# The a tiles of a graph layer multiplied in the last stage, and product batches spread over 237 groups

## The diff under test

The product batches' pace falls from 2.12 to 2.02 one-hot products a group, so that the last product stands in group 237 and not 226, and some of the groups whose steps are loaded row by row move with it. The x tiles for the a tiles are loaded by 15 DMAs, one to a group from three groups after the last product, to where the a tiles lay. The a tiles are multiplied in the last stage: one piece before the last fold is awaited, the others after the maxima have been mended, into three places of four tiles in PSUM. The bias comes as one more matmul of a tile, of ones by three bf16 parts of the bias (prepared once, by eight VectorE instructions), and VectorE adds the gathered maxima straight from PSUM.

```diff
-DIRECT_GROUPS = (35, 69, 98, 130, 162, 194, 226)
+DIRECT_GROUPS = (34, 66, 98, 130, 162, 194, 226)
-ACT_GROUPS = (47, 91, 133, 175, 221)
+ACT_GROUPS = (46, 89, 133, 174, 217)
-PACE = ((400, 2.12),)
+PACE = ((400, 2.02),)
-A_ROUND = 2
...
-    A_FROM = LAST_HOT[-1] + 5
-    A_AT = {A_FROM + i: list(range(A_ROUND * i, min(A_ROUND * (i + 1), NT))) for i in range(-(-NT // A_ROUND))}
+    XT_FROM = LAST_HOT[-1] + 3
+    XT_AT = {XT_FROM + j: j for j in range(len(TAIL))}
+    A_PLACE = [4 * ((2 - j) % 3) for j in range(len(TAIL))]
...
-        a_sb = shared[:, 0:NT * D].rearrange("p (t d) -> p t d", d=D)
-        xt_late = shared[:, NT * D:(NT + 2 * CHUNK) * D].rearrange("p (j k n) -> p j k n", k=KC, n=P)
+        summed = shared[:, 0:NT * D].rearrange("p (t d) -> p t d", d=D)
+        xt_late = shared[:, 0:NT * D].rearrange("p (t k n) -> p t k n", k=KC, n=P)
+        high, middle, bias_parts, ones_b = hot[:, 0, 0:D], hot[:, 1, 0:D], hot[:, 2, 0:D], hot[:, 3, 0:P]
...
-        acc = ps("acc", [P, ROUND, D])
+        banks_6 = ps("banks_6", [P, 2 * ROUND, D])
+        acc = banks_6[:, 0:ROUND, :]
-        ps_a = [ps(f"ps_a{i}", [P, 2, D]) for i in range(3)]
+        ps_a = [banks_6[:, ROUND + 2 * i:ROUND + 2 * i + 2, :] for i in range(3)]
...
             for g in range(NG):
-                if g == A_FROM - 2:
+                if g in XT_AT:
+                    t, n, _ = TAIL[XT_AT[g]]
                     sp.wait_ge(s_hotused, PRODUCTS * NT)
-                    for t in range(2 * CHUNK):
-                        load_tile(t)
+                    sp.dma_start(summed[:, t:t + n, :],
+                                 xt[t:t + n].rearrange("t p k n -> p t (k n)")).then_inc(s_at[XT_AT[g]], 16)
...
-                if g - 1 in A_AT:
-                    for t in A_AT[g - 1]:
-                        if t + 2 * CHUNK < NT:
-                            load_tile(t + 2 * CHUNK)
...
-                for t in A_AT.get(g, []):
-                    pe.wait_ge(s_at[t % (2 * CHUNK)], 16 * (t // (2 * CHUNK) + 1))
-                    if t == 0:
-                        pe.wait_ge(s_far, 2 * PRODUCTS)
-                    if t >= 2:
-                        pe.wait_ge(s_aev, t - 1)
+
+            def a_tiles(j):
+                t0, n, _ = TAIL[j]
+                pe.wait_ge(s_at[j], 16)
+                if j >= 3:
+                    pe.wait_ge(s_taken, j - 2)
+                for i in range(n):
+                    to = banks_6[:, A_PLACE[j] + i, :]
+                    pe.matmul(to, ones_b, bias_parts, start=True, stop=False)
                     for k in range(KC):
-                        mm = pe.matmul(ps_a[t % 2][:, 0, :], xt_late[:, t % (2 * CHUNK), k, :], theta_sb[:, k, :],
-                                       start=(k == 0), stop=(k == KC - 1))
+                        mm = pe.matmul(to, xt_late[:, t0 + i, k, :], theta_sb[:, k, :], start=False, stop=(k == KC - 1))
                     mm.then_inc(s_amm, 1)
+            pe.wait_ge(s_parts, 8)
+            pe.wait_ge(s_far, 2 * PRODUCTS)
+            a_tiles(0)
             pe.wait_ge(s_cbe, EARLY)
             pe.wait_ge(s_fold, STEPS)
...
             mm.then_inc(s_carry, 1)
+
+            pe.wait_ge(s_copied, COPIED // 2)
+            for j in range(1, len(TAIL)):
+                a_tiles(j)
...
-                for t in A_AT.get(g, []):
-                    dve.wait_ge(s_amm, t + 1)
-                    nc.vector.scalar_tensor_tensor(a_sb[:, t, :], ps_a[t % 2][:, 0, :], 1.0, bias[:], ALU.mult,
-                                                   ALU.add).then_inc(s_aev, 1)
...
-            dve.wait_ge(s_aev, NT)
             for j, (t, n, slot) in enumerate(TAIL):
-                y, z = a_sb[:, t:t + n, :], hist[:, slot:slot + n, :]
+                y, z = summed[:, t:t + n, :], hist[:, slot:slot + n, :]
                 dve.wait_ge(s_max[j], 16 * n)
-                nc.vector.scalar_tensor_tensor(y, rows[:, slot:slot + n, :], 1.0, y, ALU.mult,
+                dve.wait_ge(s_amm, NORMALISED[j])
+                nc.vector.scalar_tensor_tensor(y, rows[:, slot:slot + n, :], 1.0,
+                                               banks_6[:, A_PLACE[j]:A_PLACE[j] + n, :], ALU.mult,
                                                ALU.add).then_inc(s_taken, 1)
```

More of the change, by code:

```diff
@@ L129, in build @@
     assert (NT - 1) % X_TILES == 0 and EMPTIED < NG and max(X_AT) < NG
-    assert ENDS_AT < NG and max(A_AT) < NG and max(CONVERTED_AT) < LATE and max(SIGN_AT) < EDGES_AT
+    assert ENDS_AT < NG and max(CONVERTED_AT) < LATE and max(SIGN_AT) < EDGES_AT
     GATHERED = [k for k in range(STEPS) if k not in EARLY_OF and k not in PRODUCT_OF and k not in DIRECT_OF
@@ L151, in build @@
                              default=None))
+    XT_AT = {XT_FROM + j: j for j in range(len(TAIL))}
+    A_PLACE = [4 * ((2 - j) % 3) for j in range(len(TAIL))]
+    assert max(XT_AT) < NG
     NORMALISED = [sum(n for _, n, _ in TAIL[:j + 1]) for j in range(len(TAIL))]
@@ L183, in build @@
         split = shared[:].bitcast(BF16).rearrange("p (s t d) -> p s t d", s=SPLITS, d=D)
-        a_sb = shared[:, 0:NT * D].rearrange("p (t d) -> p t d", d=D)
-        xt_late = shared[:, NT * D:(NT + 2 * CHUNK) * D].rearrange("p (j k n) -> p j k n", k=KC, n=P)
-        assert (NT + 2 * CHUNK) * D <= NT * D * SPLITS // 2
+        summed = shared[:, 0:NT * D].rearrange("p (t d) -> p t d", d=D)
+        xt_late = shared[:, 0:NT * D].rearrange("p (t k n) -> p t k n", k=KC, n=P)
         work = sb("work", [P, 4 * D + max(4 * D, HOT * AT_ONCE * P // 2)])
@@ L190, in build @@
         hot = work[:, 4 * D:4 * D + HOT * AT_ONCE * P // 2].bitcast(BF16).rearrange("p (i e) -> p i e", i=HOT)
-        assert KC * AT_ONCE * P <= 4 * D
+        high, middle, bias_parts, ones_b = hot[:, 0, 0:D], hot[:, 1, 0:D], hot[:, 2, 0:D], hot[:, 3, 0:P]
+        assert KC * AT_ONCE * P <= 4 * D and D <= AT_ONCE * P and HOT >= 4
         batch = sb("batch", [P, AT_ONCE * (D + 2 * P)])
@@ L330, in build @@
         s_ends = sem("last_edges_ready")
-        s_at = [sem(f"xt_tile_loaded{i}") for i in range(2 * CHUNK)]
+        s_parts = sem("bias_parts_made")
+        s_at = [sem(f"xt_tiles_loaded{j}") for j in range(len(TAIL))]
         s_amm = sem("a_tile_in_psum")
-        s_aev = sem("a_tile_evacuated")
         s_pad = sem("short_tile_cleared")
@@ L364, in _ @@
             xt_flat = xt_sb.rearrange("p j k n -> p j (k n)")
-            late_flat = xt_late.rearrange("p j k n -> p j (k n)")
             table = b_table.rearrange("(c j p) d -> c p j d", j=CHUNK, p=P)
@@ L418, in _ @@
             by_load = x[0:(NT - 1) * P].rearrange("(c t p) d -> c p t d", p=P, t=X_TILES)
[L420 to L424, removed]
             for g in range(NG):
@@ L967, in _ @@
                     nc.vector.memset(fix[:], -FLT_MAX).then_inc(s_cleared, 1)
+                if g == XT_FROM:
+                    dve.wait_ge(s_hotused, PRODUCTS * NT)
+                    nc.vector.memset(ones_b, 1.0).then_inc(s_parts, 1)
+                    nc.vector.memset(bias_parts, 0.0).then_inc(s_parts, 1)
+                    nc.vector.tensor_copy(high, bias[:]).then_inc(s_parts, 1)
+                    dve.wait_ge(s_parts, 3)
+                    nc.vector.tensor_copy(bias_parts[0:1, :], high[0:1, :]).then_inc(s_parts, 1)
+                    nc.vector.scalar_tensor_tensor(bias[:], high, -1.0, bias[:], ALU.mult, ALU.add).then_inc(s_parts, 1)
+                    dve.wait_ge(s_parts, 5)
+                    nc.vector.tensor_copy(middle, bias[:]).then_inc(s_parts, 1)
+                    dve.wait_ge(s_parts, 6)
+                    nc.vector.tensor_copy(bias_parts[32:33, :], middle[32:33, :]).then_inc(s_parts, 1)
+                    nc.vector.scalar_tensor_tensor(bias_parts[64:65, :], middle[64:65, :], -1.0, bias[64:65, :], ALU.mult,
+                                                   ALU.add).then_inc(s_parts, 1)
                 if g == EMPTIED:
```

## What the kernel has to compute

```python
x_src, x_dst = x[src], x[dst]                        # x is 6250 x 256; 100000 edges, sorted by dst
theta_x = (x_dst - x_src) @ theta_w.T + theta_b
phi_x = x_src @ phi_w.T + phi_b
e = relu(theta_x + phi_x)
out = segment_max(e, dst, num_segments=6250)
out = where(isfinite(out), out, 0.0)
return layernorm(x + out)                            # over the 256 features, no scale or shift
```

## Where the time went without the edit

| | |
|---|---|
| time, median of 3 runs | 1013.01 us (1011.88 to 1015.67) |
| profiled execution: time, span | 1013.1 us, 1011.2 us |
| PE (TensorE matmul) busy | 830.6 us, 82% |
| DVE (VectorE) busy | 696.5 us, 69% |
| POOL (GpSimd) busy | 749.6 us, 74% |
| ACT (ScalarE) busy | 420.7 us, 42% |
| granted TensorE clock, mean | 0.929 |
| chain that ended last, by engine | PE 37%, POOL 23%, DMA 16%, DVE 11%, issue 11%, ACT 2% |

### One profiled run, no edit

The page is one execution under the profiler, slowest core; times in us unless marked ns, Lnnn a source line. Parts: engine busy times, 40 slices in busy tenths (PEclk is TensorE's granted clock), DMA queues, the critical chain, the costliest instruction groups (busy, mean ns, idle before and its releaser), DMA issues.

```text
span 1011.2 us, 18234 instructions
## 1 busy us (share of the span) xinstructions
PE 830.6 (82%) x3875; PEld 438.5 (43%) x3875; DVE 696.5 (69%) x1805; ACT 420.7 (42%) x935; POOL 749.6 (74%) x788
## 2 busy tenths in 40 slices
PE   5978999999999999999999999999998946551000
PEld 5743444445454554454555454455543334440000
DVE  6755666667776766676768676767676546557798
ACT  3832344344444444443444443444432232211466
POOL 7777777777777777777777777777777777775773
PEclk9989999999999999999999999999999969975555
DMA  8965767687868777878777877777767789975465
GB/s 276 378 211 182 227 227 234 215 273 234 266 214 267 244 238 250 265 219 261 242 250 235 268 229 251 241 250 240 264 216 236 244 278 295 289 239 193 125 207 176
DMA packets 117748, 243.95 MB, mean 241 GB/s; under 512 B 20241, under 2 KB 58982, under 8 KB 117638
## 3 DMA queue, kind: packets, MB, share of 16 engines
q1 hardware_dynamic: 78244, 138.69, 37.7%
q0 software_dynamic: 37488, 102.39, 35.8%
q10 hardware_dynamic: 1906, 1.72, 0.6%
HBM read 127.30 MB, written 115.45 MB: 240 GB/s over the span
## 4 chain that ended last, share of the span: by engine, by line
PE 37%; POOL 23%; DMA 16%; DVE 11%; issue 11%; ACT 2%; ACTq 0%; DVEq 0%; SPq 0%; POOLq 0%
PE ps_a L683 32%; POOL rows L488 21%; DMA rows<-b_table,idx 12%; DVE acc L917 4%; PE ps_rows L707 2%; DMA b_table<-rows 2%; POOL rows L514 2%; DVE shared L1024 1%; PE ps_d L719 1%; DVE shared L1021 1%; DVE stats L1038 1%; ACT rows L542 1%; DVE work L865 1%; PE ps_rows L699 1%; POOL early L474 1%
## 5 line engine op out<-in xcount | busy, mean ns | idle before, releaser
L488 POOL DMA_INDIRECT rows<-b_table,idx x679 | 646.4, 952 | 207.0 <-issue 179.3
L683 PE MATMUL ps_a<-work,shared 128*128 128x512 bf16 x2940 | 661.5, 381 | 22.6 <-DVE work L865 22.3
L917 DVE SCALAR_TENSOR_TENSOR acc<-acc,reset,rows 128x256 f32<-128x256 f32 x674 | 331.5, 492 | 241.2 <-DMA rows<-b_table,idx 189.9
L683 PEld LDWEIGHTS ps_a<-work,shared 128*128 128x128 bf16 x2940 | 286.2, 98 | 365.9 <-DVE work L865 27.5
L590 ACT COPY hist<-acc 128x512 f32<-128x512 f32 x389 | 221.1, 592 | 224.7 <-DVE acc L917 222.8
L865 DVE TENSOR_SCALAR work<-batch,node 128x512 bf16<-128x512 int16 x490 | 160.1, 370 | 4.8 <-PE ps_a L683 4.7
L745 PE MATMUL ps_a<-theta_sb,shared 128*128 128x256 f32 x196 | 56.8, 444 | 39.4 <-DVE shared L973 32.4
L598 ACT ACTIVATE ps_d<-ps_d,part_up 128x391 f32<-128x391 f32 x98 | 55.2, 563 | 64.6 <-issue 61.2
L745 PEld LDWEIGHTS ps_a<-theta_sb,shared 128*128 128x128 f32 x196 | 41.4, 222 | 54.7 <-issue 41.3
L474 POOL DMA_INDIRECT early<-in_x,idx_first x51 | 51.5, 1010 | 17.1 <-issue 15.2
L514 POOL DMA_INDIRECT rows<-runmax,end_row x49 | 48.4, 987 | 16.3 <-issue 14.6
(11 more groups left out here) (133 smaller groups left out, 441.3 us busy)
## 6 DMA issues: line engine op xcount, KB each, us to landing
runmax<-hist SPq DMA_DIRECT2D x260, 384.0 KB
direct<-b_table SPq DMA_DIRECT2D x896, 1.0 KB
rows<-b_table,idx POOLq DMA_INDIRECT x679, 3.0
b_table<-rows SPq DMA_DIRECT2D x7, 896.0 KB, 8.6
shared<-in_xt SPq DMA_DIRECT2D x49, 128.0 KB, 4.4
early<-in_x SPq DMA_DIRECT2D x12, 512.0 KB
out<-hist SPq DMA_DIRECT2D x11, 512.0 KB, 3.3
late_max<-b_table ACTq DMA_DIRECT2D x256, 1.0 KB
```

The costliest lines, as they stand in the source:

```text
L488: pool.indirect_dma_start(out=rows[:, PLACE[k], :], out_offset=None, in_=b_table, in_offset=bass.IndirectOffsetOnAxis(ap=idx[:, k:k + 1], ...
L683: mm = pe.matmul(ps_a[banks(b)[k]][:].rearrange("p j d -> p (j d)"), split[:, part, t, k * P:(k + 1) * P], hot[:, i % HOT, :], start=(t == ...
L917: nc.vector.scalar_tensor_tensor(new, former, reset[:, k:k + 1], row_at(k), ALU.min, ALU.max).then_inc(s_fold, 1)
```

## A guess before measuring

GpSimd's back-to-back stream of 679 gathers was taken to bound the kernel almost to the end, unchanged. With 0.5 us saved on VectorE, 0.5 us lost to x loads and about zero in the last stage: 1013.0 us, range 1009 to 1019.

## Measured

| | before | after |
|---|---|---|
| time, median of 31 runs | 1012.80 us | 1015.12 us |
| profiled execution: span | 1011.2 us | 1013.9 us |
| first gather of the folds starts | 70.83 us | 71.16 us |
| last gather of the folds starts | 923.03 us | 924.10 us |
| last fold starts | 927.20 us | 927.57 us |

A forecast was written before the change was run, and what follows sets the result against it.

The forecast's parts named there:

- the sum of "about zero": Last stage: TensorE's added pieces of a tiles were to leave its length unchanged, at about zero.
- So VectorE stays the limit and the sum is about zero: Last stage: VectorE's 5.17 us a piece was to exceed TensorE's 4.4 us, which starts some 4 us ahead of the gathers.
- the gathers of the folds run back to back at either pace: Fold phase: GpSimd's 679 gathers, 853.4 us, were to be shortened neither by the slower pace nor by TensorE's lighter load.
- VectorE's lighter load during the folds: Fold phase: 49 bias additions leave VectorE and 196 a-tile products leave the groups; given 0.5 us saved.
- the denser loads of x: Late folds: x loads packed closer, DMA engines already 0.92 busy; given 0.5 us lost.
- TensorE's clock: Last stage: strongest way to slower; staying at 0.50, a piece takes about 8 us, end near 1033 us; early rise expected.
- the 4.4 that were estimated: Last stage: TensorE's time for a four-tile piece, eight products at 0.444 us plus four bias products at 0.2 us.

## Review

### Why the prediction was wrong

The forecast was 1013.0 us and no change; the change costs 2.3 us. The time lies within the stated range, but the sum of "about zero" for the last stage was wrong: that stage, from its first gather to the end, takes 78.6 us where it took 77.0 us. It works in pieces of up to four tiles of 128 nodes; GpSimd issues a gather for each tile, and VectorE then adds a to the gathered maxima and normalises them.

**The main cause is that the addition's operand moved from SBUF to PSUM, and with it which of GpSimd's gathers are held up by VectorE.** With that operand alone put back in SBUF (a tiles still multiplied, their values left out of the sum), the changed kernel took 1013.35 us, a ratio to before of 1.0004 (0.9995 to 1.0013), and its last stage 77.1 us, as before. What is left of the 2.3 us is 0.4 us, with an interval from -0.5 to 1.3, which is not told from nothing. With the operand alone moved to PSUM in the kernel before, that took 1014.56 us, a ratio of 1.0018 (1.0009 to 1.0027), though no a tile is multiplied in its last stage.

**The mechanism.** A gather normally takes 0.95 us on GpSimd. One that starts d us into a VectorE operation on 128x1024 elements with both tensor operands in SBUF took about 2.04 - d us, as long as d was under 1.09 us: 1.96 us at d = 0.08, 1.62 at 0.43, 1.10 at 0.94. With one operand in PSUM, all 33 gathers that started under the addition, from 0.06 to 1.05 us into it, took 0.94 or 0.95 us, in three traces. The Trainium skill has this rule in "SBUF — State Buffer", section "Who interferes with whom": a VectorE instruction with two SBUF inputs contends with a GpSimd instruction that reads SBUF. The traces agree: the gathers, whose row numbers lie in SBUF in this kernel, lost up to 1.0 us each.

**Why a lighter operation made it worse.** With the addition in SBUF, the third gather of the fifth piece was held once, 1.63 us. That shifted the gathers against VectorE, and the rest started 0.98 us or more into its operations, where little is lost; VectorE became the limit from the fifth piece on, at 5.17 us a piece. With the addition from PSUM, that gather passed, and the next one, the last of its piece, was held by the operation behind it. VectorE waits for just that gather before its next addition, so the next pieces fell into the same place: last gathers of 1.62, 1.78 and 1.50 us in a row, and VectorE waiting for gathers until the seventh piece. That the order repeats is seen in the traces; that the wait makes it repeat is argued from them.

**The step that failed** is "So VectorE stays the limit and the sum is about zero". It compared VectorE's 5.17 us a piece with TensorE's work, and took GpSimd's gathers as given. They need 5.0 us for four, 0.17 us less than VectorE, and the operation that the change rewrote runs beside them. What it reads decides which gather waits. In its place the runs showed gathers held for 2.05 us up to the seventh piece (0.68 us before), VectorE waiting for them until that piece, and a stage 1.57 us longer.

**Off that path, point by point.** That the gathers of the folds run back to back at either pace was right: 852.2 us from first start to last before, 852.9 after. The changed kernel took 852.3 with the addition from SBUF, which is the same program up to the last stage, and 853.0 with the old pace put back, so the 0.7 us are not shown to be the change's. VectorE's lighter load during the folds was forecast to save 0.5 us, and the denser loads of x to cost as much. From the last gather's start to the last fold's it took 4.17 us before and 3.47 after; but the kernel before with the operand alone moved to PSUM, also the same program up to the last stage, took 3.54, so no saving is shown. The mending of the maxima that cross partitions, from the last fold's start to the last stage's first gather, took 7.75 us instead of 6.99: the changed kernel and three made from it show 7.3 to 8.2 us, the one before and one made from it 7.0. After the change GpSimd was released there 0.91 us after VectorE's last result, by the profile when the last write of maxima had landed; before, VectorE's result was the last to arrive. Leaving out 48 of the 49 late a tiles gave 7.3 us and did not bring 7.0 back, so the cause is open. Both together, from the last gather of the folds to the first of the last stage, took 11.2 us before and after. What the loads of x cost no run isolates.

In the profiled executions the sum is: first gather 0.33 us later, stream 0.74 longer, folds 0.70 sooner behind it, mending 0.76 longer, last stage 1.57 longer; together 2.70 us, the difference of the spans. Of these terms only the last is shown to come from the change.

**TensorE's clock**, the way to a slower end that was feared, did not matter. The window from 920 to 930 us shows 0.50, the one to 940 us 0.71, the one to 960 us 1.00. A tile took 1.9 us at first and 0.97 us from 936 us on, so a piece of four took 3.9 us, near the 4.4 that were estimated. That estimate was near by luck: it counted two products to a tile at 0.444 us each, one after the other, where the 196 records are four to a tile and overlap.

### What to carry to other kernels

Where GpSimd issues indirect gathers beside VectorE, count the SBUF tensors that each VectorE operation reads: it costs the gather, not VectorE, and a stretch of gathers with 0.17 us to spare in five can become the limit. Moving one operand to PSUM took away a hold here, but the hold that was left fell on the gather that the next piece waited for; look at where in the VectorE operation each gather starts. And before a difference of some tenths of a us between two traces is put down to a change, compare traces of kernels that are the same up to that point: the lag of the last fold behind the last gather was 4.17 and 3.54 us in two such kernels, nearly as far apart as before and after the change (4.17 and 3.47).

### What the runs showed of the hardware

- A gather that started under a two-operand SBUF operation lasted until about 2.04 us after that operation's start, wherever in its first 1.09 us it began; it was not slowed in proportion.
- VectorE itself was not slower for it, nor for its operand's place: the addition took 1.22 us from PSUM and 1.23 us from SBUF when the gathers were held.
- TensorE's granted clock, 0.50 after 60.18 us without work (868 to 928 us), rose to 1.00 in the last stage, while TensorE worked without a break: a tile took 1.9 us before 936 us and 0.97 us after.
